# Attention: one query tile of each head takes its row maximum from a score and the relu of a difference

## The edit

For the fourth score of each head (`n = 3`, query tile 6), the second matmul takes 64 rows in place of 32: its own and those of the first half of the keys. GpSimd has negated the query side of its own 32 rows, so its result is the first half's score minus the second's. ScalarE makes relu of the negative of that difference into SBUF. VectorE adds it to the first half's score, which gives the larger of each pair of keys, and takes the maximum in the same instruction, over 512 columns. The maxima are no longer negated by VectorE; the two constant rows of the exponent's matmul are -1 in place of 1. TensorE waits for GpSimd's negation where it waited for the load of the operands.

```diff
+        PAIRED = [3]
@@ TensorE, score(n)
                     if n == 0:
-                        pe.wait_ge(s_mop[b], 64 * filled(q, r, 2))
+                        pe.wait_ge(s_less, i + 3)
                     for half in range(2):
-                        lo = 32 * (u + half)
+                        both = half == 1 and n in PAIRED
+                        lo, hi = 32 * (u + half - both), 32 * (u + half) + SROWS
                         last = nc.tensor.matmul(psS[n % 2][:, half, :],
-                                                maxop[b][lo:lo + SROWS, 0, qt % 4 * P:(qt % 4 + 1) * P],
-                                                maxop[b][lo:lo + SROWS, 1, :], start=True, stop=True)
+                                                maxop[b][lo:hi, 0, qt % 4 * P:(qt % 4 + 1) * P],
+                                                maxop[b][lo:hi, 1, :], start=True, stop=True)
@@ VectorE, step
-                        nc.vector.tensor_reduce(nmax[r % 2][:, qt:qt + 1], psS[n % 2][:], AX.XY, ALU.max,
-                                                negate=True).then_inc(s_max, 1)
+                        if n in PAIRED:
+                            dve.wait_ge(s_more, len(PAIRED) * (i + 2) + PAIRED.index(n) + 1)
+                            dve.sem_inc(s_go, 1)
+                            nc.vector.tensor_tensor_reduce(
+                                out=junk[:], in0=psS[n % 2][:, 0, :], in1=more[:], scale=1.0,
+                                scalar=-3.0e38, op0=ALU.add, op1=ALU.max,
+                                accum_out=qmax[r % 2][:, qt:qt + 1]).then_inc(s_max, 1)
+                        else:
+                            nc.vector.tensor_reduce(qmax[r % 2][:, qt:qt + 1], psS[n % 2][:], AX.XY, ALU.max)\
+                                .then_inc(s_max, 1)
@@ ScalarE, step: ahead of the exponential n (n = 6 for PAIRED = [3])
+                    if live(at, 2) and n % 4 == 2 and n // 2 in PAIRED:
+                        k = PAIRED.index(n // 2)
+                        act.wait_ge(s_s, 8 * (i + 2) + n // 2 + 1)
+                        if k == 0 and later(at, 2, 1):
+                            act.wait_ge(s_max, 8 * (i + 1) + PAIRED[-1] + 1)
+                        nc.scalar.activation(more[:], psS[n // 2 % 2][:, 1, :], ACT.Relu, scale=-1.0)\
+                            .then_inc(s_more, 1)
@@ GpSimd: between the two halves of the diagonal of step i, for head i + 3
+            def turn_round(b, age):
+                pool.drain()
+                pool.wait_ge(s_mop[b], 64 * age)
+                for n in PAIRED:
+                    lo, c = 32 * (2 * (n % 2) + 1), ORDER[n] % 4 * P
+                    tile = maxop[b][lo:lo + SROWS, 0, c:c + P]
+                    nc.gpsimd.tensor_tensor(tile, none[lo:lo + SROWS, 0:1].to_broadcast([SROWS, P]), tile,
+                                            ALU.subtract)
+                    pool.drain()
+                pool.sem_inc(s_less, 1)
                     for h in range(2):
+                        if h == 1 and live(at, 3):
+                            turn_round((r + 3) % NBUF, filled(q, r, 3))
@@ host
-    kbias[6 * KT:] = np.ones((2, L), bf16)
+    kbias[6 * KT:] = -np.ones((2, L), bf16)
```

More of the change, by code:

```diff
@@ L801, in phase_attention_last @@
         vst = [m.sb(f"vst{s}", [P, KT, VW]) for s in range(2)]
-        nmax = [m.sb(f"nmax{s}", [P, KT]) for s in range(2)]
+        qmax = [m.sb(f"qmax{s}", [P, KT]) for s in range(2)]
         none = m.sb("none", [P, KT])
+        more, junk = m.sb("more", [P, HALF]), m.sb("junk", [P, HALF])
         mpart = [m.sb(f"mpart{s}", [P, 4, KT], BF16) for s in range(2)]
@@ L813, in phase_attention_last @@
         s_mp, s_mt = m.sem("s_mp"), m.sem("s_mt")
+        s_less, s_more, s_go = m.sem("s_less"), m.sem("s_more"), m.sem("s_go")
         s_t, s_exp = m.sem("s_t"), m.sem("s_exp")
@@ L1262, in step @@
                 for n in range(16):
+                    if live(at, 2) and n % 4 == 2 and n // 2 in PAIRED:
[3 more added lines that the diff above has]
+                            act.wait_ge(s_max, 8 * (i + 1) + PAIRED[-1] + 1)
+                        if k > 0:
+                            act.wait_ge(s_max, 8 * (i + 2) + PAIRED[k - 1] + 1)
+                        nc.scalar.activation(more[:], psS[n // 2 % 2][:, 1, :], ACT.Relu, scale=-1.0)\
+                            .then_inc(s_more, 1)
                     if live(at, 0):
@@ L1302, in normalise @@
                 last.then_inc(s_xn, 1)
-            steps(act, step, -1, 66)
+            steps(act, step, -2, 66)
             for n in range(LEAD, groups):
@@ L1314, in _ @@
             nc.gpsimd.memset(none[:], 0.0)
+            def turn_round(b, age):
[8 more added lines that the diff above has]
+                pool.sem_inc(s_less, 1)
+            pool.drain()
+            for b in range(2):
+                turn_round(b, 1)
             x = g.xt
@@ L1321, in step @@
             def step(i, r, at, q):
+                if at == -1:
+                    turn_round(2, 1)
                 if live(at, 1):
-                    mp, nm = mpart[(r + 1) % 2], nmax[(r + 1) % 2]
+                    mp, nm = mpart[(r + 1) % 2], qmax[(r + 1) % 2]
                     pool.wait_ge(s_max, 8 * (i + 2))
```

## The program it belongs to

```python
x = x + 0.5 * ffn(layernorm(x))          # x: (4, 1024, 128)
x = x + attn(layernorm(x))
x = x + 0.5 * ffn(layernorm(x))

def attn(x):                             # 16 heads of 8 dims, 4 batches: 64 heads
    q, k, v = ...                        # x @ w_qkv
    s = einsum('bhid,bhjd->bhij', q, k) * 8 ** -0.5 + phi_bias(1024)
    return (softmax(s) @ v) @ w_proj + b_proj

def ffn(x):                              # top-1 of 8 experts, hidden 512
    h = x @ w1[e] + b1[e]; a, g = split(h)
    return (a * sigmoid(g)) @ w2[e] + b2[e]
```

## Where the time went without the edit

| | us |
|---|---|
| median of three | 1122.52 (1122.46 to 1123.76) |
| the profiled execution | 1121.95 |
| its span in the profile | 1120.1 |
| TensorE matmuls busy | 976.1 (87%) |
| VectorE busy | 912.1 (81%) |
| ScalarE busy | 727.0 (65%) |
| GpSimd busy | 358.8 (32%) |

### Its profile

One profiled execution on the slowest core, in us unless ns is written; L12 is line 12 of the kernel. 1 busy time (PEld: TensorE's weight loads), 2 busy tenths in 40 slices (PEclk: granted clock), 3 DMA queues, 4 the chain that ended last, 5 costly groups with the idle time before them and its releaser, 6 DMA issues. The chain is left out here.

```text
span 1120.1 us, 36169 instructions
## 1 busy us (share of the span) xinstructions
PE 976.1 (87%) x11663; PEld 545.5 (49%) x11667; DVE 912.1 (81%) x1801; ACT 727.0 (65%) x1573; POOL 358.8 (32%) x468
## 2 busy tenths in 40 slices
PE   5529998574999999999999999999999988549996
PEld 4429998340333333333333333333333336539996
DVE  6447886547999999999999999999999977538885
ACT  1114443461888888888888888888888883224443
POOL 1623444003233332323232323333232323624343
PEclk9999999795999999999999999999999998559999
DMA  9622221685222222222222222222222445622220
GB/s 286 254 67 68 67 66 35 189 278 153 57 71 67 72 72 61 72 69 68 70 62 74 73 64 70 64 72 72 62 71 69 103 106 177 236 67 71 63 67 26
DMA packets 84957, 106.70 MB, mean 95 GB/s; under 512 B 15835, under 2 KB 68065, under 8 KB 84368
## 3 DMA queue, kind: packets, MB, share of 16 engines
q1 hardware_dynamic: 79344, 93.51, 29.0%
q0 software_dynamic: 5568, 12.63, 3.3%
HBM read 74.14 MB, written 36.55 MB: 99 GB/s over the span
## 5 line engine op out<-in xcount | busy, mean ns | idle before, releaser
L1126 DVE TENSOR_REDUCE nmax<-psS 128x1 f32<-128x1024 f32 x512 | 600.9, 1218 | 38.2 <-PE psS L979 30.6
L1269 ACT ACTIVATE big<-psE 128x512 f32<-128x512 f32 x1024 | 553.0, 598 | 100.7 <-PE psE L964 98.2
L964 PE MATMUL psE<-qop,kop 122*32 122x512 bf16 x4096 | 317.8, 384 | 5.0 <-ACT big L1269 3.6
L1341 POOL TENSOR_TENSOR big<-big,const 128x512 f32<-128x512 f32 x128 | 162.8, 1272 | 442.0 <-ACT big L1269 442.0
L997 PE MATMUL psV<-big,vst 128*9 128x256 f32 x4096 | 265.9, 379 | 1.3
L979 PE MATMUL psS<-maxop 32*128 32x512 bf16 x1024 | 176.5, 393 | 27.7 <-DVE nmax L1126 13.3
L997 PEld LDWEIGHTS psV<-big,vst 128*9 128x9 f32 x4096 | 101.6, 90 | 115.6 <-issue 12.4
L964 PEld LDWEIGHTS psE<-qop,kop 122*32 122x32 bf16 x4096 | 90.6, 95 | 131.1 <-ACT big L1269 58.9
L979 PEld LDWEIGHTS psS<-maxop 32*128 32x128 bf16 x1024 | 48.0, 91 | 188.0 <-issue 114.0
L733 ACT ACTIVATE sigb<-psGb,w1sb 128x128 f32<-128x128 f32 x156 | 44.6, 369 | 61.5 <-PE psGb L645 61.5
L733 ACT ACTIVATE siga<-psGa,w1sa 128x128 f32<-128x128 f32 x156 | 44.6, 369 | 60.4 <-PE psGa L645 60.4
(11 more groups left out here) (190 smaller groups left out, 919.9 us busy)
## 6 DMA issues: line engine op xcount, KB each, us to landing
maxop<-qk_parts SPq DMA_DIRECT2D x256, 64.0 KB, 1.9
qop<-qk_parts SPq DMA_DIRECT2D x64, 144.0 KB
kop<-qk_parts SPq DMA_DIRECT2D x64, 144.0 KB
weighted_sums<-osum SPq DMA_DIRECT2D x64, 128.0 KB
qk_parts<-part SPq DMA_DIRECT2D x16, 384.0 KB, 3.6
xsa<-sorted_a SPq DMA_DIRECT2D x39, 128.5 KB, 2.1
xsb<-sorted_b SPq DMA_DIRECT2D x39, 128.5 KB
w1a<-in_w SPq DMA_DIRECT2D x1, 4128.0 KB
```

The source lines that it names most:

```text
L964: last = nc.tensor.matmul(psE[BANK[turn]][32 * c:32 * c + 32, :], kop[b][0:TROWS, lo:lo + 32], qop[b][0:TROWS, half * HALF:(half + 1) * HALF],
L1126: nc.vector.tensor_reduce(nmax[r % 2][:, qt:qt + 1], psS[n % 2][:], AX.XY, ALU.max, negate=True).then_inc(s_max, 1)
L1269: nc.scalar.activation(prob[r % 2][:, lo:lo + HALF], psE[BANK[16 * (r % NBUF) + n]][:], ACT.Exp).then_inc(s_exp, 1)
L1341: nc.gpsimd.tensor_tensor(dst, dst, diag[:, 4 * h:4 * h + 4, :], ALU.mult).then_inc(s_diag, 1)
```

## A guess before measuring

With VectorE off the path, TensorE and ScalarE, coupled through three psE banks, were taken to bound the kernel. A period near 9.8 us saves 0.2 us for each of about 60 heads, 12 us: 1111 us, range 1099 to 1127 us.

## Measured

New time over old: 1.0162, so slower.

The changed kernel took 1139.64 us (median of 7, 1137.67 to 1140.97) beside 1121.5 us for the kernel before (median of 8). The ratio is 1.0162, with a 95% interval of 1.0145 to 1.018. That is 18.1 us more, or 0.28 us for each of 64 heads. The forecast was 1111 us.

A forecast was written before the change was run, and what follows sets the result against it.

The forecast's parts named there:

- TensorE's extra time: TensorE's paired score: its two matmuls no longer overlap, so the pair at 0.39 us could take 0.2 us more.
- TensorE's 9.4 us of work: TensorE's own chain in a head: four quarters without a wait, each 2.35 us; 9.6 us with the change.
- period of 10.0 us: Time of one head before the change, counted as ten groups of eight maxima in 100 us.
- TensorE's waits for VectorE: Waits in TensorE's queue, 6.9 us in ten heads, expected to shrink as VectorE leaves the path.
- VectorE's saving: VectorE swaps a 1.22 us reduce for a 0.62 us pass; busy time falls from 9.4 to 8.8 us a head.
- The relu costs 0.60 us of ScalarE: ScalarE gains a relu of 128x512, 0.6 us, and rises from 8.75 to 9.35 us a head.
- the way to a slower kernel at 1131 us: Relu ahead of exponentials that free psE banks: its 0.6 us shows in full, period 10.15 us; chance of slower 0.23.
- the 0.2 us a head that the forecast itself put on that delay: ScalarE's queue: the relu was expected to delay the exponentials behind it by 0.2 us, the period settling near 9.8 us.

## Afterwards

### Why the prediction was wrong

The prediction was 1111 us, 12 us less than before, with 0.66 for faster; the kernel took 1139.64 us, 18.1 us more than its 1121.5 us.

In what follows the scores and maxima of a head are numbered 0 to 7 in TensorE's order, and the paired one is score 3. With two score tiles in turn, score n waits until VectorE has finished maximum n - 2.

**The main cause is the 64-row matmul of the paired score.** It shares rows with its neighbour and starts 0.31 us after it, where two matmuls of separate 32-row groups start together. TensorE does its work in a fixed order on the loop that sets the period, so the delay shows in the head: score 3 to score 4 went from 2.17 to 2.48 us. Over 64 heads that would be 0.31 x 64 = 20 us; a head became 0.27 us longer (10.11 to 10.38 us). The unchanged kernel with that matmul alone took 1138.14 us beside 1120.47 us for the kernel before (ratio 1.0144, 1.0116 to 1.0172), 17.7 us more. The changed kernel with 32 rows in its place, and all else of the change kept, took 1118.97 us (ratio 0.9982, 0.9966 to 0.9998).

**The step that failed first: TensorE's extra time was taken for slack.** The prediction saw that the pair would no longer overlap and put 0.2 us on it, where the trace has 0.31 us. The larger error was to add it to TensorE's 9.4 us of work, get 9.6 us, and find that under the period of 10.0 us that it had counted (10.11 us from one head's transpose to the next). TensorE's waits for VectorE stand ahead of a score and could not take up time that is added behind them. An addition between one pair of scores and the next counted almost in full, 17.7 us of 20, while the engine still shows idle time elsewhere.

**The step that failed second: VectorE's saving was taken for a saving of the period.** VectorE was busiest of the engines that work on a head besides TensorE, 94 us in 100, and the prediction let its 0.6 us come off the path and expected TensorE's waits for VectorE to shrink from 6.9 us in ten heads. They grew: 9.7 us in 100 us for the full maxima alone. The size of the saving was nearly right, 0.52 us (1.22 us down to 0.70 us with the read of the accumulator). But with two score tiles in turn, each half of a head has two routes of equal length, one through maxima 0, 1, 4 and 5 and one through 2, 3, 6 and 7. On a route two maxima are followed by 2.2 us of TensorE's fixed order, and VectorE does its other two maxima meanwhile. The fourth maximum is on one of them only. Cut to half its columns in the unchanged kernel, with nothing added anywhere, it gave 5.9 us (1115.76 beside 1121.71 us); the second maximum, which is on the other route, cut as well, 27.8 us (1093.87 us).

**What was right.** The relu costs 0.60 us of ScalarE, as put, and ScalarE had room for it. The forecast that it would delay the exponentials enough to matter, kept as the way to a slower kernel at 1131 us, is not what happened: with the relu in place and the matmul at 32 rows the kernel was as fast as before or 0.2% faster. Nor did the 0.2 us a head that the forecast itself put on that delay show as a longer head: it took 10.06 us with the relu, and 10.11 us in the kernel before. Against the 5.9 us that a shorter fourth maximum gave without it, the relu with the fused pass and the negation may take up to about 4 us. So the way to the slower side was named with the wrong mechanism. GpSimd's negation took 0.40 us a head, and nothing in the run with 32 rows shows a loss from it.

**One later account fell too.** I first held that only maxima 0, 1, 4 and 5 are on the loop, and expected 1103 us from pairing the second score with 32 rows. It took 1119.77 us: the wait moved from scores 3 and 7 to scores 1 and 5, and the second route held the period.

Two small questions stay open. The share of the 0.31 us that belongs to the shared rows and the share that a change of the row count alone would take were not separated by a run; groups of matmuls that share all their rows without such a change start 0.22 us apart, so an estimate is 0.22 and 0.09 us. And the 5.9 us that the shorter fourth maximum gave, where two strictly equal routes would have given nothing, was not traced further.

### What to carry to other kernels

When no engine is full, follow one item around the loop (bank free, score, maximum, bank free) and list which instructions stand on it before pricing a change; time taken from an instruction beside it turns into waiting (here 0.54 us of VectorE a head gave 5.9 us of a possible 35), and time added to an in-order engine on it counts almost in full even if that engine shows idle time (17.7 us of 20). With two buffers in turn there can be two loops of equal length: cutting one maximum gave 5.9 us, cutting one on each gave 27.8 us. A matmul widened so that it covers its neighbour's rows gives up their overlap, here 0.31 us each time, and that belongs in the sum as a term on the path.

### What the runs showed of the hardware

- Two matmuls of 32 rows and 512 columns in different row groups take 0.39 us together; the same pair with the second at 64 rows, over the first one's rows, takes 0.70 us, at a granted clock of 1.00. Groups of exponent matmuls that share all their rows, at one row count, start 0.22 us apart.
- The fused add and maximum over 128x512 took 0.69 us on VectorE and came with a read of the accumulator of 0.08 us that starts 0.62 us after it. So the halved pass costs 0.70 us and not half of the 1.22 us of a 1,024-column maximum; the gain of halving the columns this way is 0.52 us. A plain maximum over 512 columns took 0.68 us in the timeline of the run that halves two of them.
- GpSimd needed 0.40 us for a subtraction of 32x128 in bf16, twice what it takes for 128x8 in the same stretch (0.20 us).
